# Causal masks split into 32-column products beside the P x V pieces, the second score pass three units behind the first, and another order of loading and folding the weights

### What does this kernel compute?

```python
c_kv = x @ Wdkv.T
q = (x @ Wdq.T @ Wuq.T).reshape(B, T, nh, hs).transpose(0, 2, 1, 3)
q_lat = jnp.einsum('bhtd,hdl->bhtl', q, k_eff)          # k_eff = (Wdq.T @ Wuq.T @ Wuk) by heads
scores = jnp.einsum('bhtl,bsl->bhts', q_lat, c_kv) / jnp.sqrt(jnp.float32(hs))
scores = jnp.where(causal[None, None, :, :], scores, jnp.finfo(scores.dtype).min)
attn = jax.nn.softmax(scores, axis=-1)
y = jnp.einsum('bhtl,hld->bhtd', jnp.einsum('bhts,bsl->bhtl', attn, c_kv), v_eff)
x = _layernorm(x + y)
h = jax.nn.gelu(mxfp4_matmul(x, q_up, s_up) + up_bias)
x = _layernorm(x + mxfp4_matmul(h, q_dn, s_dn) + down_bias)
```

### What does the change do?

A diagonal mask becomes four products of 128 columns, each with 32 identity columns as weights and written to 32 partitions; these cover the four 32 x 32 squares on the diagonal. What lies above the squares is masked by seven further contraction rows of the stacks (threshold rows, 96 to 103 and 99 to 106 rows). P x V is issued in eight pieces per batch, four of p0 and four of p1, and both masks of a unit follow directly behind a piece. LEAD goes from 4 to 3; the q projection and the nmax transposes move; P x V has two banks in place of one and a side bank. VectorE finishes the split of the maxima before the second normalisation. In the prologue the weights have semaphores of their own, x is transposed and projected between the folds, five stacking DMAs of batch 0 go out from ScalarE's queue, the constant rows come from GpSimd's queue, and the FFN weights are loaded after the first batches.

```diff
     MROW = NPROD * D
-    ROWS = MROW + 3
+    NTHR = 7
+    SROW = MROW + NTHR
+    ROWS = SROW + 3
...
-            LEAD = 4
+            LEAD = 3
             PS1, PS2, PROJ = bank[0:2], bank[2:4], bank[4:6]
-            PV, SIDE = bank[6], bank[7]
+            PV = bank[6:8]
...
 def _(sp):
-    sp.dma_start(wuq2[:, :, 0:L], Wuq.rearrange("(c p) l -> p c l", p=P)).then_inc(w_loaded, 16)
     sp.dma_start(x_in[0][:], x_v[:, 0:TB, :]).then_inc(x_loaded[0], 16)
+    sp.dma_start(wuq2[:, :, 0:L], Wuq.rearrange("(c p) l -> p c l", p=P)).then_inc(wuq_loaded, 16)
+    sp.dma_start(wo, Wo.rearrange("(c p) m -> p c m", p=P)).then_inc(wo_loaded, 16)
...
     sp.dma_start(x_in[1][:], x_v[:, TB:2 * TB, :]).then_inc(x_loaded[1], 16)
-    sp.dma_start(w_raw[:, 0:CC * F], up_w.rearrange("(c p) f -> p c f", p=P)).then_inc(ffn_loaded, 16)
-    sp.dma_start(w_raw[:, CC * F:], dn_w.rearrange("(f p) c -> p f c", p=P)).then_inc(ffn_loaded, 16)
-    sp.dma_start(dn_bias[:], dn_b.partition_broadcast(P)).then_inc(ffn_loaded, 16)
...
             sp.wait_ge(nmT_saved, b.n + 1)
-            sp.dma_start(q_stk[b.m][MROW:ROWS, :, :], nmT[:, :]).then_inc(nmax_loaded[b.m], 16)
+            sp.dma_start(q_stk[b.m][SROW:ROWS, :, :], nmT[:, :]).then_inc(nmax_loaded[b.m], 16)
         if live(i, s + 2):
...
                 for done, names, parts, stk in ((qs, Q_PARTS, qp, q_stk), (ks, K_PARTS, kp, k_stk)):
+                    if stk is k_stk and part < 2 and i is None and s == -2:
+                        continue
                     sp.wait_ge(done, b.n + 1)
...
                                 parts[part][:, :, :].rearrange("p c t -> p (c t)")).then_inc(stk_loaded[b.m], 16)
+        if i is None and s == -2:
+            sp.dma_start(w_raw[:, CC * F:], dn_w.rearrange("(f p) c -> p f c", p=P)).then_inc(ffn_loaded, 16)
+            sp.dma_start(dn_bias[:], dn_b.partition_broadcast(P)).then_inc(ffn_loaded, 16)
         if live(i, s + 3):
...
                          cc_low[L:2 * L, :].bitcast(F32)).then_inc(cc_stacked[b.m], 16)
+        if i is None and s == -3:
+            sp.dma_start(w_raw[:, 0:CC * F], up_w.rearrange("(c p) f -> p c f", p=P)).then_inc(ffn_loaded, 16)
     for s in range(-3, 4):
...
-    def first_scores(b, u):
+    def diagonal_mask(bank_of, mask):
+        ps = bank_of[:, :].rearrange("p (h k) -> p h k", k=P)
+        for t in range(P // BLK):
+            rows = slice(t * BLK, (t + 1) * BLK)
+            mm(ps[rows, :, rows], ident_bf[:, rows], mask[:, :, rows], stop=False, skip_group_check=True)
+    def first_mask(b, u):
         if u == 0 and b.known == 0:
...
-        if u == 0:
-            pe.wait_ge(stk_loaded[b.m], (b.round + 1) * (16 * 2 * NPROD))
         if u >= 2 or b.after(1):
             pe.wait_ge(max_done, b.n * U + (u - 1))
+        diagonal_mask(PS1[u % 2], mask_qk)
+    def first_scores(b, u):
+        if u == 0:
+            if b.known == 0:
+                pe.wait_ge(thr_set, 6 * 16)
+            pe.wait_ge(stk_loaded[b.m], (b.round + 1) * (16 * 2 * NPROD))
         qb, kb, h0, diagonal = unit(u)
+        if not diagonal:
+            if u >= 2 or b.after(1):
+                pe.wait_ge(max_done, b.n * U + (u - 1))
         ps = PS1[u % 2][:, :].rearrange("p (h k) -> p h k", k=P)
-        if diagonal:
-            mm(ps[:], ident_bf[:], mask_qk[:], stop=False, skip_group_check=True)
         for j in range(G):
-            last = mm(ps[:, j, :], q_stk[b.m][0:MROW, h0 + j, qb * P:(qb + 1) * P],
-                      k_stk[b.m][0:MROW, h0 + j, kb * P:(kb + 1) * P],
+            last = mm(ps[:, j, :], q_stk[b.m][0:SROW, h0 + j, qb * P:(qb + 1) * P],
+                      k_stk[b.m][0:SROW, h0 + j, kb * P:(kb + 1) * P],
                       start=not diagonal and j == 0, stop=j == G - 1, skip_group_check=True)
         last.then_inc(s1_ready, 1)
+    def second_mask(b, u):
+        if u >= 2 or b.after(1):
+            pe.wait_ge(exp_done, b.n * U + (u - 1))
+        diagonal_mask(PS2[u % 2], mask_kq)
     def second_scores(b, u):
         if u == 0:
             pe.wait_ge(nmax_loaded[b.m], (b.round + 1) * 16)
-        if u >= 2 or b.after(1):
-            pe.wait_ge(exp_done, b.n * U + (u - 1))
         qb, kb, h0, diagonal = unit(u)
+        if not diagonal:
+            if u >= 2 or b.after(1):
+                pe.wait_ge(exp_done, b.n * U + (u - 1))
         ps = PS2[u % 2][:, :].rearrange("p (h q) -> p h q", q=P)
-        if diagonal:
-            mm(ps[:], ident_bf[:], mask_kq[:], stop=False, skip_group_check=True)
         for j in range(G):
...
     def nmax_transposes(b):
         pe.wait_ge(nm_split, (b.n + 1) * NM_STEPS)
-        if b.after(2):
-            pe.wait_ge(yn_done, (b.n - 2) * TB + 1)
-        elif b.after(1):
-            pe.wait_ge(nmT_saved, b.n)
+        if b.after(1):
+            pe.wait_ge(yT_saved, b.n * 2 - 1)
         for t in range(TB):
-            last = nc.tensor.transpose(SIDE[:, :].bitcast(BF16)[:, t * P:(t + 1) * P],
+            last = nc.tensor.transpose(PV[0][:, :].bitcast(BF16)[:, t * P:(t + 1) * P],
                                        nm_part[:, t, :, :], ident_bf[:])
         last.then_inc(nmT_ready, 1)
-    def values(b, g):
-        pe.wait_ge(exp_done, b.n * U + (3 * g + 3))
+    def y_cols(g):
+        return slice((g % 2) * T, (g % 2) * T + T)
+    def values_first(b, g):
+        pe.wait_ge(exp_done, b.n * U + (3 * g + 2))
         if g == 0:
             pe.wait_ge(v_saved, b.n + 1)
-        if g % 2 == 0 and (b.after(1) or g == 2):
-            pe.wait_ge(yT_saved, b.n * 2 + g // 2)
-        cols = (g % 2) * T
+            pe.wait_ge(nmT_saved, b.n + 1)
+        if g == 2 and b.after(1):
+            pe.wait_ge(yn_done, b.n * TB - 1)
+        ps = PV[g // 2][:, y_cols(g)]
         for j in range(G):
             h = G * g + j
-            mm(PV[BLK * j:BLK * (j + 1), cols:cols + T], v_sb[b.m][:, 0, h, :], p0[:, h, :],
+            mm(ps[BLK * j:BLK * (j + 1), :], v_sb[b.m][:, 0, h, :], p0[:, h, :],
                stop=False, skip_group_check=True)
+    def values_second(b, g):
+        pe.wait_ge(exp_done, b.n * U + (3 * g + 3))
+        ps = PV[g // 2][:, y_cols(g)]
         for j in range(G):
             h = G * g + j
-            last = mm(PV[BLK * j:BLK * (j + 1), cols + P:cols + T], v_sb[b.m][:, 1, h, :], p1[:, h, :],
+            last = mm(ps[BLK * j:BLK * (j + 1), P:T], v_sb[b.m][:, 1, h, :], p1[:, h, :],
                       start=False, skip_group_check=True)
         last.then_inc(pv_ready, 1)
     def y_transposes(b, t):
-        ps = SIDE if t == 0 else PROJ[0]
+        ps = PV[1] if t == 0 else PROJ[0]
         if t == 0:
             pe.wait_ge(yT_saved, (b.n + 1) * 2)
-            if b.known is None or b.known + 1 < NB:
-                pe.wait_ge(nmT_saved, b.n + 2)
-            else:
-                pe.wait_ge(yn_done, b.n * TB - 1)
         elif b.known is None or b.known + 4 < NB:
...
         for u in range(U):
+            second, has_second, v = ((old, has_old, u + U - LEAD) if u < LEAD else
+                                     (now, has_now, u - LEAD))
+            diagonal = unit(u)[3]
+            if u in (0, 3) and has_old:
+                values_first(old, u // 3 + 2)
+            if u in (2, 5) and has_old:
+                values_second(old, u // 3 + 2)
+            if u in (6, 9) and has_now:
+                values_first(now, u // 3 - 2)
+            if u in (8, 11) and has_now:
+                values_second(now, u // 3 - 2)
+            if u == 1 and has_now:
+                nmax_transposes(now)
+            if diagonal and has_nxt:
+                first_mask(nxt, u)
+            if diagonal and has_second:
+                second_mask(second, v)
             if has_nxt:
                 first_scores(nxt, u)
-            if u == 1 and has_now:
-                nmax_transposes(now)
-            if u < LEAD and has_old:
-                second_scores(old, u + U - LEAD)
-            if u >= LEAD and has_now:
-                second_scores(now, u - LEAD)
-            if u == 0 and has_far:
+            if has_second:
+                second_scores(second, v)
+            if u == 1 and has_far:
                 projection(far, wq2, 0, PROJ[1], q_ready)
...
                 projection(far, wk2, 1, PROJ[0], k_ready)
-            if u == 3 and has_old:
-                values(old, 2)
             if u == 4 and has_nxt:
...
                 x_transposes(farther)
-            if u == 6 and has_old:
-                values(old, 3)
             if u == 7 and has_farther:
...
                 y_transposes(old, 0)
-            if u == 9 and has_now:
-                values(now, 0)
             if u == 10 and has_old:
                 y_transposes(old, 1)
-            if u == 11 and has_now:
-                values(now, 1)
-    pe.wait_ge(const_made, 6)
-    pe.wait_ge(w_loaded, 7 * 16)
+    pe.wait_ge(const_made, 2)
+    pe.wait_ge(wd_loaded, 2 * 16)
     for c in range(CC):
```

(141 more changed lines are left out.)

### What does the profiler show before the change?

One profiled execution on the slowest core, in us unless ns is written; L12 is line 12 of the kernel. 1 busy time (PEld: TensorE's weight loads), 2 busy tenths in 40 slices (PEclk: granted clock), 3 DMA queues, 4 the chain that ended last, 5 costly groups with the idle time before them and its releaser, 6 DMA issues. The chain is left out here.

```text
span 466.9 us, 12179 instructions
## 1 busy us (share of the span) xinstructions
PE 416.6 (89%) x4149; PEld 323.2 (69%) x4149; DVE 357.3 (77%) x888; ACT 297.4 (64%) x535; POOL 160.5 (34%) x299
## 2 busy tenths in 40 slices
PE   2658899999999999999999989767999999999980
PEld 2436677777777777777777766436899888788870
DVE  1327888899889889888888988577566886786776
ACT  1313686787786677768768666645777667667650
POOL 4011332432433333233243341234006347347451
PEclk9957999999999999999999999996999999999995
DMA  6356544544554553454464351000000100110112
GB/s 192 124 157 192 140 118 137 155 135 106 153 153 118 159 137 112 138 148 118 123 165 128 83 148 26 4 2 0 2 0 1 45 18 32 45 45 0 45 46 91
DMA packets 46863, 43.64 MB, mean 93 GB/s; under 512 B 5201, under 2 KB 46569, under 8 KB 46825
## 3 DMA queue, kind: packets, MB, share of 16 engines
q1 hardware_dynamic: 46672, 43.08, 32.3%
q10 hardware_dynamic: 153, 0.07, 0.1%
HBM read 11.21 MB, written 4.19 MB: 33 GB/s over the span
## 5 line engine op out<-in xcount | busy, mean ns | idle before, releaser
L754 DVE TENSOR_REDUCE nmax<-bank 128x4 f32<-128x512 f32 x192 | 130.6, 687 | 36.2 <-PE bank L311 35.2
L545 ACT ACTIVATE p<-bank 128x512 f32<-128x512 f32 x192 | 112.9, 595 | 57.0 <-PE bank L311 53.9
L311 PE MATMUL bank<-k_stk,q_stk 96*128 96x128 bf16 x768 | 76.7, 223 | 1.2 <-DVE nmax L754 1.2
L311 PEld LDWEIGHTS bank<-k_stk,q_stk 96*128 96x128 bf16 x768 | 55.6, 99 | 29.1 <-issue 9.9
L311 PE MATMUL bank<-q_stk,k_stk 99*128 99x128 bf16 x768 | 73.9, 218 | 0.5 <-ACT p L545 0.5
L1076 ACT ACTIVATE h_f<-bank,up_bias 128x512 f32<-128x512 f32 x64 | 44.0, 688 | 38.6 <-PE bank L1039 37.4
L1187 DVE TENSOR_TENSOR h_lo<-h_f,h_hi 128x512 fp32r<-128x512 f32 x64 | 53.0, 836 | 20.2 <-ACT h_hi L1084 20.1
L311 PEld LDWEIGHTS bank<-q_stk,k_stk 99*128 99x128 bf16 x768 | 56.5, 97 | 16.1 <-ACT p L545 0.7
L1049 PE MATMUL bank<-w_q,h_hi 128*128 128x256 f32 x256 | 66.0, 292 | 1.1 <-DVE h_lo L1187 0.9
L1049 PE MATMUL bank<-w_q,h_lo 128*128 128x256 f32 x256 | 63.9, 280 | 0.0
L311 PE MATMUL bank<-mask_qk,ident_bf 128*128 128x512 bf16 x128 | 50.3, 393 | 8.3 <-DMA k_stk<-k_part 7.2
(11 more groups left out here) (142 smaller groups left out, 693.8 us busy)
## 6 DMA issues: line engine op xcount, KB each, us to landing
q_stk<-q_part SPq DMA_DIRECT2D x96, 128.0 KB, 2.4
k_stk<-k_part SPq DMA_DIRECT2D x96, 128.0 KB, 2.4
x_in<-in_L_attn_x_dram SPq DMA_DIRECT2D x16, 256.0 KB, 2.9
xr<-in_L_attn_x_dram SPq DMA_DIRECT2D x16, 256.0 KB, 2.9
out_dram<-y SPq DMA_DIRECT2D x8, 512.0 KB, 2.9
cc<-cc_low SPq DMA_DIRECT2D x32, 64.0 KB, 2.0
w_raw<-in_L_ffn_up_kernel_dram SPq DMA_DIRECT2D x1, 1024.0 KB, 7.9
w_raw<-n_L_ffn_down_kernel_dram SPq DMA_DIRECT2D x1, 1024.0 KB, 8.4
```

What stands on the lines that cost most here:

```text
L311: return nc.tensor.matmul(o, lhsT, rhs, start=start, stop=stop, **kw)
L545: nc.scalar.activation(dst, PS2[u % 2][:, :].rearrange("p (h q) -> p h q", h=G), ACT.Exp, scale=SCALE).then_inc(exp_done, 1)
L754: nc.vector.tensor_reduce(nmax[:, u % 3, h0:h0 + G], PS1[u % 2][:, :].rearrange("p (h k) -> p h k", h=G), axis=AX_X, op=ALU.max, negate=Tr ...
```

### What were the times without the change?

| | |
|---|---|
| time, median of 3 | 468.45 us (468.29 to 469.4) |
| the profiled execution | 468.87 us, span 466.9 us |
| PE / PEld busy | 416.6 us (89%) / 323.2 us (69%) |
| DVE / ACT / POOL busy | 357.3 us (77%) / 297.4 us (64%) / 160.5 us (34%) |
| mean granted clock of TensorE | 0.96 |
| data moved by DMA | 43.64 MB |

### Did it help?

Run time went up by 4.3%.

The changed kernel takes 491.07 us (median; 485.45 to 494.25) against 468.37 us before: ratio 1.043, 95% interval 1.038 to 1.049. It is slower, where 445.5 us was predicted. The profiled execution took 485.45 us, with a span of 483.7 us.

The account below looks back on a forecast made before the run. TensorE was taken to bound the kernel, busy 49.46 of 50 us in attention, with VectorE nearly binding. 468.45 less 21 in attention and 2 in the prologue, FFN unchanged, gave 445.5 us, 8 in 10 between 436 and 460.

Parts of the forecast that it names:

- a gain of 21 us in the steps of attention: Attention: 1.3 us saved in each of 16 steps, 21 us in all.
- 2 us in the prologue: Prologue, where TensorE waits 4.84 us for the stacks of k: new load order and second queue give back 2 us.
- the 1.3 us that a step was to win: Attention step of 16.7 us: TensorE's saving of 1.5 us, with 0.2 taken off for VectorE.
- the forecast of the masks: TensorE's 16 masks a step: each falls from 0.22 us to 0.085, saving 1.4 us a step.
- the sum of a step: Attention step: masks save 1.4 us, further switches add 0.6, TensorE needs 15.2, and 0.2 is taken off for VectorE.
- TensorE saves 1.5 us and needs 15.2 us a step: TensorE in an attention step of 16.7 us: its own work falls by 1.5 us to 15.2.
- A mask in quarters: Mask on TensorE as four products of 128 columns: 0.055 us by columns, 0.2 by P x V pace, 0.085 taken.
- A visit to narrow columns: TensorE around P x V: four further switches into narrow columns at 0.15 us each, 0.6 us a step.
- VectorE nearly binds: Attention step: VectorE has 14.4 us of work against TensorE's 15.2, so 0.2 us is taken off the gain.
- The way to slower that was named: Attention steps: masks at issue pace, four switches and a doubled maxima wait lose 0.84 us a step; 480 us, slower 0.09.
- the wait for the transfer of the maxima: Attention step, slower case: the maxima are needed one unit earlier, which doubles their transfer wait of 0.34 us.

### Why was the prediction wrong?

The prediction was 445.5 us, by a gain of 21 us in the steps of attention and 2 us in the prologue; the kernel went from 468.4 to 491.1 us. The main cause is two things that the prediction did not look for, both on TensorE's path:

1. The body of TensorE's loop over the steps became too long to be kept across a jump back. The masks in quarters, 16 masks a step and three steps in the body, add 144 products and as many weight loads to the body's 618 of each. From then on each round fetched its instructions again. The trace shows stops of 6.43 and 6.83 us at the two jumps, a granted clock of 0.50 behind them (7.0 and 7.4 us with it), and instruction packets inside the loop where the kernel before has none. The prediction put nothing for this. Writing the loop out straight took 16.6 us off (474.4 us), and did nothing for the kernel before (467.7 against 468.4). Issuing each mask of the kernel before as four products, which gives its body the same 762 products with the old order and the old waits, made the same stops: 6.0 and 5.9 us. The Trainium skill, "Runtime: NRT & Kernel Launch", section "Instruction fetch mechanics", says that a taken branch whose target is not in the window forces a fetch by DMA before execution goes on; by that rule a longer body stops at each jump, and the traces agree, with 6 to 7 us each. The same section of the Trainium skill gives that window as two pages of 16 KiB, 256 instructions each, and TensorE's store as 128 KiB, 2,048 instructions. Neither is the limit seen here: the kernel before jumped back over a body of about 1,330 instructions in its trace and fetched nothing, and the changed one did not keep a body of about 1,610.

2. A shared bank made TensorE wait for ScalarE. The transposes of the maxima moved to the bank of the first half of P x V, so they need ScalarE's copy of y, and the change had also moved that copy from unit 11 to unit 0 of the next step, behind a copy that waits for VectorE. The prediction asked of none of the new waits in the diff when it would be met. The wait was 1.4 to 2.0 us in 12 of the 16 steps, more than the 1.3 us that a step was to win, so that the step stayed at 16.88 us against 16.8 before. Moving that copy back to unit 11, with the bank still shared, took 18.6 us off (472.5 us).

Either one alone repaired leaves the kernel slower than before, by 1.5% (the loop written out) and 1.3% (the copy moved); both repaired make 458.4 us, 1.8% faster. So the step that failed is not the forecast of the masks. It is the sum of a step, which took TensorE's own work of 15.2 us and 0.2 us for VectorE as the whole step and put every new wait and the longer loop at nothing; the traces showed 1.4 to 2.0 us of wait in 12 of 16 steps and 7.0 and 7.4 us at the two jumps.

Point by point:

- That TensorE saves 1.5 us and needs 15.2 us a step was about right: it needs 14.96. Its two terms were off in opposite ways. A mask in quarters costs 0.055 us, a quarter of 0.22 as counted by columns, where 0.085 was taken: 0.9 us a step in place of 1.4. A visit to narrow columns costs 0.11 us on the way in and 0.11 on the way out, where 0.15 was taken, which makes four more visits 0.9 us in place of 0.6. The Trainium skill, "TensorEngine Tiling (Array Packing)", section "Key Properties", says that changing the tiling mode drains TensorE; the 0.33 us in place of 0.22 between mask and scores agree.
- That VectorE nearly binds, with 0.2 us taken off for it, named the right engine and too small a price. With both causes repaired the step is 16.05 us, and putting 0.45 us of scores ahead of the transposes moved it only to 15.93 us and the time to 457.6 us. VectorE's work in a step was counted as 14.4 us; in the repaired kernel it is busy for 15.1 us and idle for 0.9. Most of the growth is one small operation of the quantising (128 x 8 values), 0.72 us in place of 0.16; why it takes longer is not shown. A step of 16.05 us where 15.4 was forecast makes 10 of the 13 us by which even the repaired kernel stays above the forecast; the prologue's 2 us are most of the rest.
- That the prologue gives 2 us back was wrong. The scores waited less for the stacks of k (1.47 us in place of 4.84), but then 3.1 us for the transfer of the next latent part; step 0's transposes came at 46.71 us in place of 46.30.
- The way to slower that was named, narrow products at the pace of issue (0.2 us a mask), did not happen: a mask took 0.055 us. Nor did the wait for the transfer of the maxima double. The kernel did become slower, but not by that way.

Open: why the stop is 6 to 7 us (each of its halves of about 3 us has one 16 KB packet of instructions, and why two are needed is not shown), how long the body may be between the two lengths measured, and how much of the gains is clock: of the copy's 18.6 us the traces show 13.3 as shorter steps, of the loop's 16.6 us they show 8, because the clock fell more often at waits in the traced run with the loop written out.

### What carries over to other kernels?

When a change adds instructions to a loop, count the engine's instructions in the loop body and look at the instruction queue inside the loop. No packets means that the body is kept; about a fifth more instructions turned each jump back into a stop of 6 to 7 us. Packets alone are no loss: the loop written out fetched nearly as many and did not stop. The engine's loop can be written out alone, with the loops of the others kept. When a change lets one engine reuse a bank, follow the release to the queue of the engine that gives it, and to what stands ahead of it there, before any gain is counted. A gain on the busiest engine ends at the next engine's whole chain, not at its busy time.

### What did the runs show of the hardware?

- Products in four column groups of 32 ran fully side by side: four of 128 columns take 0.05 to 0.06 us start to start, a quarter of one of 512 columns (0.22 us).
- A change between narrow and full columns costs 0.11 us each way. Splitting every mask where it stood, which made 15 more such visits a step, cost 2.9 us a step; beside a piece of P x V the visit is shared.
- A body of 618 products with their weight loads was kept across jumps, with no q8 packet in 109 us. One of 762 was fetched again in each round, 7 to 9 packets in 50 us, and stopped TensorE for 5.9 to 6.8 us a jump. The same steps written out fetched 6 or 7 packets in 50 us and did not stop. Behind a stop the granted clock was 0.50 over 4 us of full work, which brought the cost of a jump to 7.0 and 7.4 us.
